# Tile numbers loaded during the sums, 24 gathers started in the scan, and a fade made by VectorE

**Profile.** One profiled execution on the slowest core, in us unless ns is written; L12 is line 12 of the kernel. 1 busy time (PEld: TensorE's weight loads), 2 busy tenths in 40 slices (PEclk: granted clock), 3 DMA queues, 4 the chain that ended last, 5 costly groups with the idle time before them and its releaser, 6 DMA issues. The chain is left out here.

```text
span 1204.6 us, 15081 instructions
## 1 busy us (share of the span) xinstructions
PE 638.4 (53%) x3198; PEld 472.5 (39%) x3198; DVE 715.7 (59%) x1733; ACT 424.6 (35%) x964; POOL 488.8 (41%) x608
## 2 busy tenths in 40 slices
PE   0276667761134394367399247326679565078330
PEld 0154545541023243233277235214558443057330
DVE  3678999999313693699954275444744545711117
ACT  0287777770003303003265064316445000465000
POOL 1135454454357067005880004710006775057760
PEclk9988777776555595578555557557789778588555
DMA  7947889960043022000110001100022221000003
GB/s 264 426 170 265 328 328 336 367 273 29 4 139 85 11 62 81 0 1 15 44 36 5 3 1 28 47 12 0 35 105 74 81 77 56 1 3 2 1 0 140
DMA packets 38972, 118.52 MB, mean 98 GB/s; under 512 B 16697, under 2 KB 26448, under 8 KB 33624
## 3 DMA queue, kind: packets, MB, share of 16 engines
q1 hardware_dynamic: 13768, 78.79, 16.8%
q0 software_dynamic: 19776, 30.28, 8.9%
q10 hardware_dynamic: 5328, 8.39, 1.9%
HBM read 107.08 MB, written 15.71 MB: 102 GB/s over the span
## 5 line engine op out<-in xcount | busy, mean ns | idle before, releaser
L1002 POOL DMA_INDIRECT l_rows<-table,l_rec_next x80 | 105.2, 1315 | 126.2 <-PE bank L1241 103.0
L1487 POOL DMA_INDIRECT far_rows<-table,l_rec x64 | 66.1, 1033 | 138.3 <-issue 138.3
L1625 POOL DMA_INDIRECT far_rows<-table,l_rec x80 | 83.2, 1040 | 72.2 <-issue 72.2
L1002 POOL DMA_INDIRECT hbuf<-table,l_rec_next x48 | 50.7, 1057 | 58.2 <-PE bank L1241 34.9
L1135 ACT ACTIVATE hbuf<-bank 128x384 f32<-128x384 f32 (+1 forms) x4 | 1.5, 384 | 206.1 <-PE bank L1183 206.1
L1420 DVE TENSOR_TENSOR acc<-acc,bank 128x264 f32 (+1 forms) x160 | 57.0, 356 | 21.2 <-PE bank L1241 16.1
L638 POOL DMA_DIRECT2D table<-row x32 | 18.1, 566 | 114.0 <-ACT row L422 71.1
L599 POOL DMA_DIRECT2D edges<-rec x79 | 42.6, 540 | 48.5 <-issue 30.7
L1519 PE MATMUL bank<-far_rows,l_place 128*128 128x256 f32 x128 | 43.4, 507 | 33.0 <-DVE acc L1564 16.9
L1356 DVE TENSOR_TENSOR l_place_h<-iota_row_h,l_rec 128x512 bf16<-128x512 bf16 x40 | 24.4, 687 | 57.2 <-issue 57.2
L1564 DVE TENSOR_TENSOR acc<-acc,bank 128x256 f32 x80 | 33.7, 421 | 40.7 <-PE bank L1519 16.4
(11 more groups left out here) (344 smaller groups left out, 2075.6 us busy)
## 6 DMA issues: line engine op xcount, KB each, us to landing
adj_rows<-in_adj_dram SPq DMA_DIRECT2D x12, 2048.0 KB, 11.8
hbuf<-in_adj_dram SPq DMA_DIRECT2D x8, 2048.0 KB, 10.3
acc<-in_adj_dram SPq DMA_DIRECT2D x8, 2048.0 KB, 12.1
gathered_rows<-in_adj_dram SPq DMA_DIRECT2D x4, 2048.0 KB, 7.6
table<-row POOLq DMA_DIRECT2D x32, 136.0 KB, 6.5
nT<-_L_gnn_neigh_turned_dram ACTq DMA_DIRECT2D x16, 256.0 KB, 12.8
x<-in_x_dram ACTq DMA_DIRECT2D x3, 1024.0 KB, 10.7
table<-far_rows SPq DMA_DIRECT2D x3, 1024.0 KB, 3.8
```

The costliest lines, as they stand in the source:

```text
L1002: self.nc.gpsimd.indirect_dma_start(self.chunks[c], None, self.table[:, :], bass.IndirectOffsetOnAxis(ap=self.rec[:, c, W_J:W_J + 1].bitca ...
L1487: nc.gpsimd.indirect_dma_start(G[j][:, u * D:(u + 1) * D], None, table[:, :], bass.IndirectOffsetOnAxis(ap=rec[:, u, W_J:W_J + 1].bitcast( ...
L1625: nc.gpsimd.indirect_dma_start(G[:, j * GROUP + u:j * GROUP + u + 1], None, table[:, :], bass.IndirectOffsetOnAxis(ap=rec[:, u, W_J:W_J + ...
```

**Starting point.**

| what | before |
|---|---|
| time, median of 3 (lowest to highest) | 1208.64 us (1205.27 to 1208.71) |
| profiled execution: own time, span | 1206.15 us, 1204.6 us |
| VectorE (DVE) busy | 715.7 us, 59% |
| TensorE (PE) busy | 638.4 us, 53% |
| GpSimd (POOL) busy | 488.8 us, 41% |
| ScalarE (ACT) busy | 424.6 us, 35% |
| mean granted TensorE clock | 0.69 of full speed |

**Task.**

```python
def reference(x, adj, ...):
    h = relu(layernorm(x)); x = x + L0(h, adj)   # attention, 8 heads of 32
    h = relu(layernorm(x)); x = x + L1(h, adj)   # attention, keys of 32, values of 128
    h = relu(layernorm(x)); x = x + L2(h, adj)   # mean of neighbours, two linear maps
    h = relu(layernorm(x)); x = x + L3(h, adj)   # sum of one column over neighbours
# L0: e[i,j,h] = leaky_relu(s_dst[i,h] + s_src[j,h]); softmax over j with adj[i,j] > 0;
#     out[i,h] = sum_j attn * Wh[j,h]; normalised over all nodes, ReLU
# L1: w[i,j] = leaky_relu(x_att[i] . neib_att[j]); softmax over neighbours; sum_j w * value[j]
```

**Change tried.** Tile numbers are read one by one: in the first pass of an attention between the products that build the one-hot tiles (VectorE) and ahead of the matmuls that use them (TensorE), and otherwise for the following pass, each behind the sum of the same chunk. The records of the following pass are therefore loaded before the sums, also behind the last pass. TensorE's matmuls for the scores stand between its turns in the first attention. GpSimd issues the first 24 gathers of the first attention inside the scan, and SyncE stores the records of the scan's last two blocks and the blank ones, starting from a chunk number that VectorE works out. The late weights are folded at the start of the stage between the attentions, and copied by ScalarE. The second attention's fade is one VectorE product.

```diff
 # scan, SyncE (was: GpSimd, store(B - 2), store(B - 1) and the blank chunks)
+                sp.wait_ge(q["record_free"], -(-EARLY // QUAD))
+                g.load_first(sp, 0, EARLY)
...
+                    for k, b in enumerate((B - 2, B - 1)):
+                        sp.wait_ge(q["record_ready"], b + 1)
...
+                                sp.dma_start(edges[:, bass.ds(at, 1), :], recs[b % 2][:, bass.ds(c + i * CH, 1), :]).then_inc(q["last_stored"], 16)
 # scan, GpSimd
-                        if b:
+                        if 0 < b < B - 1:
                             store(b - 1)
-                    store(B - 1)
...
+                    for i in range(RING):
+                        pool.wait_ge(row_out[i], 32 * (NT // RING))
+                    pool.wait_ge(q["adj_free"], NT - BUFS + 5)
                     pool.sem_inc(m.tick, 1)
...
+                    first_gathers(pool, m, g, 0, EARLY)
 # gathers
+EARLY = 24
+    def load_first(self, sp, a, b):
+        sp.dma_start(self.rec[:, a:b, :], self.edges[:, a:b, :]).then_inc(self.rec_in, 16)
 # attend
-        def load_tiles(eng, regs):
-            for c in range(PASS):
-                eng.reg_load(regs[c], rec[0:1, c, W_TILE:W_TILE + 1])
-            return [eng.snap(r, min_val=0, max_val=NT - 1) for r in regs]
+        def load_tile(eng, regs, c):
+            eng.reg_load(regs[c], g.rec[0:1, c, W_TILE:W_TILE + 1])
...
 # attend, ScalarE
-                            if folded:
-                                act.wait_ge(q["fade_ready"], it)
-                                act.wait_ge(q["merged"], it * PASS)
-                                for T in range(NT):
-                                    nc.scalar.activation(tile_of(acc, T, hw), tile_of(acc, T, hw), ACT.Copy, scale=change[:, T:T + 1]).then_inc(q["faded"], 1)
 # attend, TensorE
-                    if not folded:
-                        pe.wait_ge(m.late_in, LATE_LOADS * 16)
-                        fold_late_weights(nc, m, pe, psum)
-                        pe.wait_ge(m.late_kept, 5)
...
+                                    if opening:
+                                        for c in range(i * GROUP - GROUP, i * GROUP):
+                                            load_tile(pe, regs, c)
+                                    own_part(i - 1)
...
+                            turns(0, 6)
+                            scores_turned(0)
+                            turns(6, 7)
+                            last_turned(0)
+                            turns(7, 9)
+                            tops(0)
+                            turns(9, sets + 1)
...
                             nc.tensor.matmul(bank_sum[c % 4][:, 0:hw], one_hot(place, c), rows_of(c, 1)[:, 0, 0:hw],
                                              start=True, stop=True).then_inc(q["sum_ready"], 1)
+                            load_tile(pe, regs, c)
 # attend, VectorE
-                    if not folded:
-                        keep_late_weights(nc, m, dve, psum)
...
-                        tiles = load_tiles(dve, regs)
+                        ahead = 2 if folded else GROUP
                         for i in range(sets):
...
                                                     ALU.is_equal).then_inc(q["place_ready"], 1)
+                            if first:
+                                for c in range(i * ahead, (i + 1) * ahead):
+                                    load_tile(dve, regs, c)
...
+                            if folded:
+                                dve.wait_ge(q["fade_ready"], it)
+                                mine = acc[:, 0:NT * width].rearrange("p (a d) -> p a d", d=width)
+                                by = change[:, 0:NT].rearrange("p (a o) -> p a o", o=1).broadcast_to([P, NT, width])
+                                s.done(nc.vector.tensor_tensor(mine, mine, by, ALU.mult))
...
+                        dve.wait_ge(g.rec_in, it * 16 + 48)
+                        dve.sem_inc(m.tick, 1)
                         for c in range(PASS):
                             merge(c)
+                            load_tile(dve, regs, c)
 # after0, TensorE and ScalarE
+                pe.wait_ge(m.late_in, LATE_LOADS * 16)
+                fold_late_weights(nc, m, pe, psum)
...
+                pe.wait_ge(m.late_kept, 5)
                 turn(0)
...
+                keep_late_weights(nc, m, act, psum)
```

More of the change, by code:

```diff
@@ L384, in _ @@
                     sp.dma_start(A[T % BUFS], tile_rows(adj, T)).then_inc(adj_in[T % BUFS], 16)
-                for i in range(RING):
-                    sp.wait_ge(row_out[i], 32 * (NT // RING))
+                sp.wait_ge(q["record_free"], -(-EARLY // QUAD))
+                g.load_first(sp, 0, EARLY)
+                with ExitStack() as rc:
+                    at_chunk, stored = (rc.enter_context(sp.register(f"scan_sp_{n}")) for n in ("at", "stored"))
+                    many = [rc.enter_context(sp.register(f"scan_sp_nch{i}")) for i in range(2 * QUAD)]
+                    sp.wait_ge(q["begin_ready"], 1)
+                    sp.sem_inc(m.tick, 1)
+                    sp.reg_load(at_chunk, begin_i[0:1, 0:1])
+                    sp.reg_mov(stored, 0)
+                    for k, b in enumerate((B - 2, B - 1)):
+                        for i in range(len(QUADS[b])):
+                            sp.reg_load(many[k * QUAD + i], nch[b % 2][0:1, i:i + 1])
+                    for k, b in enumerate((B - 2, B - 1)):
+                        sp.wait_ge(q["record_ready"], b + 1)
+                        sp.sem_inc(m.tick, 1)
+                        for i in range(len(QUADS[b])):
+                            with sp.Fori(0, sp.snap(many[k * QUAD + i], min_val=1, max_val=CH)) as c:
+                                at = sp.snap(at_chunk, min_val=0, max_val=MAX_CHUNKS - PAD)
+                                sp.dma_start(edges[:, bass.ds(at, 1), :], recs[b % 2][:, bass.ds(c + i * CH, 1), :]).then_inc(q["last_stored"], 16)
+                                sp.reg_add(at_chunk, at_chunk, 1)
+                                sp.reg_add(stored, stored, 1)
+                    sp.wait_ge(q["consts"], 2)
+                    sp.sem_inc(m.tick, 1)
+                    for extra_chunks in range(0, SPARE, QUAD * CH):
+                        if extra_chunks:
+                            sp.reg_add(at_chunk, at_chunk, QUAD * CH)
+                        at = sp.snap(at_chunk, min_val=0, max_val=MAX_CHUNKS - QUAD * CH)
+                        sp.dma_start(edges[:, bass.ds(at, QUAD * CH), :], blank[:, :, :]).then_inc(q["last_stored"], 16)
+                    sp.reg_add(stored, stored, SPARE // (QUAD * CH))
+                    sp.wait_ge(q["last_stored"], sp.snap(stored) * 16)
+                    sp.sem_inc(m.tick, 1)
             @block.scalar
@@ L859, in _ @@
                                 count(b + 1)
+                        if b == B - 1:
+                            for k, last in enumerate((B - 2, B - 1)):
+                                s.done(nc.vector.tensor_copy(counted[:, k * QUAD:k * QUAD + len(QUADS[last])], nch[last % 2][:, 0:len(QUADS[last])]))
+                            s.done(nc.vector.tensor_reduce(used[:, :], total[:, :], AX.X, ALU.add))
+                            s.wait()
+                            s.done(nc.vector.tensor_reduce(begin[:, :], counted[:, :], AX.X, ALU.add))
+                            s.wait()
+                            nc.vector.tensor_tensor(begin_i[:, :], used[:, :], begin[:, :], ALU.subtract).then_inc(q["begin_ready"], 1)
                         if b:
@@ L942, in fold_late_weights @@
     for c in range(2):
-        last = nc.tensor.matmul(psum[1][:, 0:D], m.ones[:, :], m.N3T[:, c, :], start=(c == 0), stop=(c == 1))
+        last = nc.tensor.matmul(psum[5][:, 0:D], m.ones[:, :], m.N3T[:, c, :], start=(c == 0), stop=(c == 1))
     last.then_inc(m.late_folded, 1)
@@ L1009, in wait_landed, with first_gathers @@
         eng.wait_ge(self.landed[gather_group(c)], it * (16 * (b - a)) + 16 * (b - a))
-def first_gathers(pool, m, g):
-    pool.wait_ge(g.rec_in, 16)
+def first_gathers(pool, m, g, a, b):
+    pool.wait_ge(g.rec_in, 16 if a == 0 and b <= EARLY else 32)
     pool.sem_inc(m.tick, 1)
-    for c in range(PASS):
+    for c in range(a, b):
         g.chunk(c)
@@ L1078, in one_hot, with tile_number @@
             return t[:, c * P:(c + n) * P]
-        def load_tiles(eng, regs):
-            for c in range(PASS):
-                eng.reg_load(regs[c], rec[0:1, c, W_TILE:W_TILE + 1])
-            return [eng.snap(r, min_val=0, max_val=NT - 1) for r in regs]
+        def load_tile(eng, regs, c):
+            eng.reg_load(regs[c], g.rec[0:1, c, W_TILE:W_TILE + 1])
+        def tile_number(eng, regs, c):
+            return eng.snap(regs[c], min_val=0, max_val=NT - 1)
         def total_passes(eng, passes):
@@ L1097, in _ @@
                     if not folded:
-                        g.load(sp, 0)
+                        g.load_first(sp, EARLY, PASS)
```

(103 more changed lines are left out.)

90 lines of the change are left out of this document (36 added, 54 removed).

**Predicted.** VectorE, or a queue holding it up, was taken to bound the kernel where the change acts. Gains 4 + 11 + 10 + 21 + 8 + 5 + 3 = 62, less 8 and 5, gave 49 us, so 1160 us, range 1140 to 1182.

**Effect.** The edit saved 3.3% of the run time.

The changed kernel takes 1166.84 us (median of 4 runs, 1164.42 to 1167.94), the kernel before 1206.95 us in the same comparison (4 runs, 1204.72 to 1208.71): 40.1 us less, a ratio of 0.9666 with a 95% interval of 0.9640 to 0.9692. The profiled executions have spans of 1165.5 and 1204.6 us.

The account below looks back on a forecast made before the run.

Parts of the forecast that it names:

- 21 us on the weights: Start of the first attention: its first pass no longer stands behind the late weights; about 21 us leave the path.
- return in the stage between: Stage between the attentions: TensorE now does the late weights' products there, charged 5 us again.
- loads, order and sum loops: Both attentions: register loads gain 4, 11 and 10 us, TensorE's new order 5, loads in sum loops cost 8.
- the scan's drain: End of the scan: SyncE stores the last records while GpSimd gathers; VectorE's 21.91 us of idle time shrinks by 8.
- the fade: Second attention, ahead of the scores: one VectorE product, estimated at 4.5 us, replaces 32 ScalarE copies of 9.47; gain 3 us.
- first attention, pass 1: loads and order: First attention's first pass: loads mixed with one-hot products gain 4 us; TensorE's new order in the pass gives about 5.
- first attention, pass 2: First attention's second pass: loads leave the opening for the previous sum loop; capped by gathers, counted as 10 us.
- second attention, pass 1: Second attention's first pass: loads mixed with one-hot products, half of them behind the scores; gain 11 us.
- second attention, pass 2 to the raw scores: Second attention's second pass: the scores already waited 5.3 us for a gather, so nothing is counted.
- four sum loops: Sum loops of both attentions: loads moved there are mostly hidden and cost about 2 us in each, 8 us.

**Why the prediction was right, and where its sum was off.**

The prediction was 1160 us (1140 to 1182); the time was 1166.84 us.

The main cause of the gain is that VectorE stands idle for less time at the openings of the passes. Four parts of the change do that, and undone together they cost 33.1 us (1199.98 us, where the kernel before took 1207.70 us beside it). They go in two pairs.

The first pair is the opening of the first attention, 14.8 us. Before the change, VectorE copied the records of the first pass only behind the products of late weights that this stage doesn't use, and beside that GpSimd took 53 us to issue 40 gathers. Moving both out of the way moved the copy of the records from 361.74 to 337.30 us, 2.8 of these 24.4 us being an earlier start. With both put back, the kernel took 1181.66 us, 14.8 us more; with the weights alone put back 1182.38, with the gathers alone 1185.44. So neither move pays without the other. The prediction put 21 us on the weights and 5 us of return in the stage between, and the traces show 21.6 and 5.9. It did not say that the early gathers are the condition for it: that its number for the weights came out is owed to a second move that it did not price, and to that extent it is luck.

The second pair is the register loads and TensorE's new order, in which its matmuls for the scores stand between its turns of the one-hot tiles. With the first pair already back, putting these back too cost another 18.3 us (1199.98 less 1181.66).

The prediction's shares were 16 us for the late weights (21 less 5), 22 for loads, order and sum loops (4 + 11 + 10 + 5 - 8), and 11 for the scan's drain and the fade. The times give 14.8, 18.3 and, with the four parts back against the kernel before, 7.7 us. So the mechanism was right in its main parts, and not only the number.

The register loads were the second largest entry of VectorE's idle time before, 57.2 us at the openings, and the prediction held that little of it was to be had. That was right: with all of them back at the openings and TensorE's new order kept, the kernel took 1175.01 us, 8.2 us more, although 53.4 us of idle time were back. Three things held the gain down. In first passes the loads still run, at 0.35 us each, four to a product in the first attention and two in the second. In second passes the gathers, which follow the sums of the pass before, end the wait. And in the second attention the loads lengthen the sum loops.

The loads and TensorE's order cover for each other. The order alone put back cost 3.9 us (by medians whose interval is as wide), the loads alone 8.2, and both together the 18.3 us. In the first attention's second pass the order alone cost nothing (58.9 us against 59.8 from records to scores) and the loads alone 6.4 us, but both 10.2 us. The wait of 6.80 us for a gather in that pass can cover only one of them.

Term by term, in us (positive is gain; measured as differences of the lead):

| term | predicted | measured |
|---|---|---|
| scan's drain, as earlier start of the first attention | 8 | 2.8 |
| late weights leave the opening | 21 | 21.6 |
| ... and return in the stage between | -5 | -5.9 |
| first attention, pass 1: loads and order | 4 + 5 | 7.4 |
| first attention, pass 2 | 10 | 9.4 |
| second attention, pass 1 | 11 | 6.3 |
| second attention, pass 2 to the raw scores | 0 | 5.3 |
| fade | 3 | 3.8 |
| four sum loops | -8 | 0, -0.7, -5.5, -5.1 |

The sum was 49 us, the time shows 40.1. Three terms were mis-sized. That of the loads in the second attention's first pass is one; the 5.3 us of its second pass are no gain of their own but the 5.5 us of the sum loop ahead of it, handed back (below).

The drain: with the last records stored by SyncE "while GpSimd gathers", VectorE's idle time ahead of the first attention (21.91 us) was to shrink by 8 us. It shrank by 3.8 us to 18.11, and since the scan ended 1.0 us later in this trace, the first attention began 2.8 us earlier. In the kernel with all 40 gathers put back to the head of the first attention, the idle time is 14.41 us:

```profile
329.88 0.27 DVE L1330 MEMSET l_run<- 128x256 f32 x1 [14.41 <-PEq L2274]
```

So the moved stores alone give 7.5 us, close to the forecast, and the prediction's error is that it let the gathers run beside them for nothing: they take 3.7 us back. SyncE's queue in the changed kernel, and in the kernel without early gathers (start, length):

```profile
310.30 14.78 SPq L407 DMA_DIRECT2D edges<-rec  x16
325.56 1.53 SPq L416 DMA_DIRECT2D edges<-blank  x3
333.52 0.35 SPq L1033 DMA_DIRECT2D l_rec_next<-edges  x1
```

```profile
310.21 14.78 SPq L405 DMA_DIRECT2D edges<-rec  x16
325.47 1.53 SPq L414 DMA_DIRECT2D edges<-blank  x3
329.70 0.83 SPq L1030 DMA_DIRECT2D l_rec_next<-edges  x2
```

SyncE stores at the same times in both, one record chunk each 0.92 us, and ends at 327.1 and 327.0 us. The next stage begins 2.7 us later without the gathers and 6.4 us later with them. The four kernels with early gathers show 6.4 to 6.6 us, the three without 2.7. So the gathers hold the barrier by 3.7 us and take half of the drain's gain. Whether they do so by the transfers or by GpSimd itself is open, since no run separates the two. The kernel before speaks for GpSimd: there it issued the last stores itself, and the first attention began 6.9 us behind their end at 329.64 us, with the DMA engines hardly busy.

```profile
327.76 1.88 POOL L665 DMA_DIRECT2D edges<-blank  x3 [1.98 <-DMA edges<-rec]
```

The Trainium skill says (Trainium Kernel Development and Optimization, Key Constraints) that DMAs from the SyncE, ScalarE and GpSimd queues all run on the same 16 DMA engines and interleave. The trace agrees as far as it goes: these engines' mean busy share from 300 to 330 us is 0.44 with the gathers, 0.06 in the kernel without early ones and 0.02 in the kernel before.

The second attention's first pass: 11 us were expected, 6.3 came. VectorE's loads were hidden as foreseen, but TensorE loads the same 40 numbers ahead of the matmuls that use them, and VectorE then waits for those matmuls, 1.1 to 1.3 us a set of four chunks in the second half (timeline of the changed kernel):

```profile
664.63 0.57 DVE L1355 TENSOR_TENSOR l_prod<-bank,l_rows 128x396 f32<-128x396 f32 x1 [1.25 <-PE bank L1246]
...
666.86 0.57 DVE L1355 TENSOR_TENSOR l_prod<-bank,l_rows 128x396 f32<-128x396 f32 x1 [1.19 <-PE bank L1246]
```

With all loads back at the openings these waits are gone from the trace, and from one-hot tiles to raw scores the pass takes 11.2 us in place of 18.4.

The sum loops: "about 2 us in each of four loops" was wrong for each. The first attention's loops hide the loads (0 and 0.7 us), the second attention's pay 5.5 and 5.1 us. Only the last of these counts: behind the first, the second pass waits for gathers that start with the sums, so that its raw scores come 40.4 us ahead, as the sums began 40.6 us ahead. Whether VectorE's load or TensorE's sets the 0.62 us is open, since both engines load in this loop. The granted clock of TensorE doesn't explain it: at the first sums it is 0.50 in both kernels (the lower of its two levels), and the step is already 0.61 to 0.64 us against 0.51. Later in that loop it was granted 0.54 on average in the changed kernel and 1.00 before; what held it down is not shown.

**What to carry to other kernels.**

Time that one engine spends idle in one block is worth what the next queue leaves of it: 53 us of idle openings were worth 8 us, because gathers and sum loops stood right behind. Where two queues fill the same stretch, price them as the longer of the two, and move both or neither: here each move alone gained nothing (1182.38 and 1185.44 us with one of them undone, 1181.66 us with both). Price what the moved work does at its new place, too: the gathers started early took 3.7 us from the drain. A register load cost nothing in the loop that has another instruction of 0.42 us between two dependent sums, and lengthened the step from 0.51 to 0.62 us in the one that has not.

**What the runs showed of the hardware that was not expected.**

A register load takes VectorE about 0.35 us in a row of loads (13.2 to 14.6 us for 40, 1.40 us for four with a product under them), and instructions already issued run on meanwhile. The Trainium skill describes this for VectorE (Perfetto Trace Analysis, DVE / Act Engine Instruction): the sequencer pushes an instruction into a wait queue and is then ready for the next. The trace agrees in the first attention's sum loop, where 40 loads left the step at 0.68 us.

The end of the scan moved by 3.7 us with gathers in flight that the scan's code doesn't wait for, while the stores that are waited for were issued at the same times. VectorE's idle time there was 18.1 to 18.2 us in four kernels with early gathers and 14.4 us in three without.
